# Layer 1's forward stage: the group norm folded into the weights and biases of two small convolutions

**Profile.** One profiled execution on the slowest core, in us unless ns is written; L12 is line 12 of the kernel. 1 busy time (PEld: TensorE's weight loads), 2 busy tenths in 40 slices (PEclk: granted clock), 3 DMA queues, 4 the chain that ended last, 5 costly groups with the idle time before them and its releaser, 6 DMA issues. The chain is left out here.

```text
span 8750.2 us, 134889 instructions
## 1 busy us (share of the span) xinstructions
PE 7205.5 (82%) x50084; PEld 3581.2 (41%) x50084; DVE 6951.7 (79%) x6439; ACT 4038.3 (46%) x6533; POOL 434.8 (5%) x774
## 2 busy tenths in 40 slices
PE   5887888888788888888888889998888838787666
PEld 2344444444444444444444444445323314476222
DVE  7998999999899899989989999994365657433344
ACT  3554554555455455545545545552777732232000
POOL 0000000000000000000000000000022210000000
PEclk9888999999999999999999999998767759898788
DMA  3111222222222122222212221114565535565999
GB/s 105 41 39 51 74 69 60 76 69 68 65 70 73 55 78 73 62 70 73 73 56 77 71 61 46 57 51 124 150 161 144 146 81 136 113 90 79 340 356 338
DMA packets 356234, 879.24 MB, mean 100 GB/s; under 512 B 87342, under 2 KB 148191, under 8 KB 335967
## 3 DMA queue, kind: packets, MB, share of 16 engines
q1 hardware_dynamic: 283998, 598.79, 25.3%
q0 software_dynamic: 52224, 172.28, 7.1%
q10 hardware_dynamic: 19456, 100.68, 2.9%
HBM read 586.06 MB, written 285.47 MB: 100 GB/s over the span
## 5 line engine op out<-in xcount | busy, mean ns | idle before, releaser
L756 DVE SCALAR_TENSOR_TENSOR dwo<-y,wdw,dwo 128x1016 f32<-128x1016 f32 (+1 forms) x4096 | 4903.3, 1269 | 27.1 <-ACT dwo L576 17.7
L312 PE MATMUL py<-xA,wqA 128*128 128x512 f32 (+2 forms) x2640 | 1285.1, 653 | 253.3 <-ACT xB L547 232.9
L567 ACT ACTIVATE y<-py 128x512 f32<-128x512 f32 (+2 forms) x1056 | 589.0, 583 | 1292.7 <-PE py L323 785.0
L667 ACT ACTIVATE sq<-dwo 128x1024 f32<-128x1024 f32 x512 | 541.7, 1058 | 943.5 <-PE pS L375 541.1
L323 PE MATMUL py<-xB,wqB 64*128 64x512 f32 (+2 forms) x2640 | 866.0, 639 | 40.1 <-ACT y L567 25.0
L312 PEld LDWEIGHTS py<-xA,wqA 128*128 128x128 f32 (+1 forms) x2640 | 412.5, 188 | 884.2 <-issue 738.9
L384 PE MATMUL pS<-dwo 48*128 48x128 f32 x8192 | 553.5, 288 | 168.7 <-DVE dwo L756 168.6
L384 PEld LDWEIGHTS pS<-dwo 48*128 48x128 f32 x8192 | 502.6, 196 | 367.8 <-DVE dwo L756 307.8
L1769 PE MATMUL pp<-ct,w2s 96*128 96x512 f32 x768 | 451.9, 751 | 229.6 <-DMA pxA<-x 228.8
L576 ACT ACTIVATE dwo<-y,wdw 128x1024 f32<-128x1024 f32 x512 | 557.6, 1139 | 0.0
L425 PE MATMUL pC<-aT,vT 128*48 128x128 f32 x7680 | 487.7, 281 | 50.7 <-ACT o L637 44.8
(11 more groups left out here) (226 smaller groups left out, 8531.9 us busy)
## 6 DMA issues: line engine op xcount, KB each, us to landing
rA<-x_in SPq DMA_DIRECT2D x138, 512.0 KB, 4.5
x<-rA SPq DMA_DIRECT2D x128, 512.0 KB, 2.8
fxA<-x SPq DMA_DIRECT2D x128, 512.0 KB, 4.4
pxA<-x SPq DMA_DIRECT2D x64, 1024.0 KB, 29.2
out<-pxA ACTq DMA_DIRECT2D x64, 1024.0 KB, 9.5
xA<-x_in SPq DMA_DIRECT2D x112, 512.0 KB, 4.0
sA<-x_in POOLq DMA_DIRECT2D x112, 512.0 KB, 4.2
rB<-x_in SPq DMA_DIRECT2D x276, 128.0 KB, 4.7
```

What stands on the lines that cost most here:

```text
L312: return pe.matmul(out, w, xA[:, s, c * W:(c + k) * W], start=start, stop=not start)
L567: act.activation(y[:, t, r0:r0 + k, :], py[n % 2][:, 0:k * W], ACT.Copy).then_inc(y_moved, 1)
L667: act.activation(sq[:], dwo[:, t].rearrange("p r w -> p (r w)"), ACT.Square).then_inc(sq_ready, 1)
L756: dve.scalar_tensor_tensor(out=out, in0=y[:, t, dh:dh + R, lo + dw - 1:hi + dw - 1], scalar=wdw[:, t, 3 * dh + dw:3 * dh + dw + 1], in1=ou ...
```

**Starting point.**

| | us |
|---|---|
| kernel before, median of 3 runs | 8772.08 (8761.54 to 8776.88) |
| profiled execution, its own time | 8751.77 |
| its span | 8750.2 |
| forward stage, first chunk's matmul to the last row transform | about 905 of the span |
| PE busy over the span | 7205.5 (82%) |
| DVE busy over the span | 6951.7 (79%) |
| ACT busy over the span | 4038.3 (46%) |
| ACT's pass over fxA, one of 128 (median) | 1.205 |
| ACT's pass over fxB, one of 128 (median) | 1.229 |

**Reference program.**

```python
def _gn(v, G=32, eps=1e-5):
    g = v.reshape(B_, G, C_ // G, H_, W_)
    m = jnp.mean(g, axis=(2, 3, 4), keepdims=True)
    s = jnp.var(g, axis=(2, 3, 4), keepdims=True)
    return ((g - m) / jnp.sqrt(s + eps)).reshape(v.shape)
...
x1 = _c1x1(x, conv1_w)
x_0, x_05, x_1 = (x1[:, :C0], x1[:, C0:C1 - C0], x1[:, C1 - C0:C1])
Fre = _frft2d(x_05.astype(C64), angle)
mag, pha = (jnp.abs(Fre), jnp.angle(Fre))
...
fre = jnp.fft.rfft2(x_1)
fm, fp = (jnp.abs(fre), jnp.angle(fre))
...
x_0o = _c1x1(x_0, conv_0_w, conv_0_b)
...
x = x + _L0_conv_ref(_gn(x), ...)
x = x + _L1_conv_ref(_gn(x), ...)
```

**Change tried.** The scale is multiplied into the two sets of weights once per image (VectorE, `wsA` and `wsB`); the shift is multiplied with the unscaled weights by 16 products of one column (PE, `shift`), and what they give is added as the bias when ACT moves the two results out of PSUM. ACT's two passes over x and the semaphore `x_ready` are gone; PE waits for the load itself.

```diff
+    wsA, wsB = sb("w_nA", [CA, 2, PAD]), sb("w_nB", [CB, 2, PAD])
+    bc, bcur = sb("b0s", [128, 1]), sb("f_bias", [128, 2])
...
             def chunk(b, i):
                 s, g = i % 2, b * NCH + i
-                pe.wait_ge(x_ready, g + 1)
+                pe.wait_ge(f_x[i % XS], 32 * (b * (NCH // XS) + i // XS + 1))
...
-                    for half, (wh, x) in enumerate(((w, xA), (v, xB))):
+                    for half, (wh, x) in enumerate(((wsA, xA), (wsB, xB))):
                         for q in range(128 // PAD):
-                            mm = pe.matmul(p[s][q * PAD:(q + 1) * PAD, 0:QP], wh[:], x[:, i % XS, q * QP:(q + 1) * QP],
+                            mm = pe.matmul(p[s][q * PAD:(q + 1) * PAD, 0:QP], wh[:, k, :], x[:, i % XS, q * QP:(q + 1) * QP],
                                            start=(half == 0), stop=(half == 1), skip_group_check=True)
...
+            def shift(b):
+
+                pe.wait_ge(gset, b + 1)
+                for k, (w, v) in enumerate(((w0A, w0B), (wA, wB))):
+                    for half, (wh, g) in enumerate(((w, gcur[:, 2:3]), (v, gcur[0:CB, 3:4]))):
+                        for q in range(128 // PAD):
+                            mm = pe.matmul(pW[q * PAD:(q + 1) * PAD, k:k + 1], wh[:], g, start=(half == 0), stop=(half == 1),
+                                           skip_group_check=True)
+                mm.then_inc(shifted, 1)
+
             def body(b, before):
+                shift(b)
                 for i in range(NCH):
                     chunk(b, i)
...
-            def chunk(b, i):
-                s, g = i % XS, b * NCH + i
-                act.wait_ge(f_x[s], 32 * (b * (NCH // XS) + i // XS + 1))
-                if i == 0:
-                    act.wait_ge(gset, b + 1)
-                act.activation(xA[:, s, :], xA[:, s, :], ACT.Identity, bias=gcur[:, 2:3], scale=gcur[:, 0:1])
-                act.activation(xB[:, s, :], xB[:, s, :], ACT.Identity, bias=gcur[0:CB, 3:4],
-                               scale=gcur[0:CB, 1:2]).then_inc(x_ready, 1)
-
             def move(b, i):
                 s, g = i % 2, b * NCH + i
+                if i == 0:
+                    act.wait_ge(bset, b + 1)
                 act.wait_ge(x0_done, g + 1)
...
-                act.activation(s1[:, s, :], pX[s][:, 0:QP], ACT.Identity, bias=bc[:, 0:1]).then_inc(x0_moved, 1)
+                act.activation(s1[:, s, :], pX[s][:, 0:QP], ACT.Identity, bias=bcur[:, 0:1]).then_inc(x0_moved, 1)
...
-                act.activation(s2[:, s, :], pY[s][:, 0:QP], ACT.Copy).then_inc(x1_moved, 1)
+                act.activation(s2[:, s, :], pY[s][:, 0:QP], ACT.Identity, bias=bcur[:, 1:2]).then_inc(x1_moved, 1)
...
             def body(b, before):
-                chunk(b, 0)
                 for i in range(NCH):
-                    if i + 1 < NCH:
-                        chunk(b, i + 1)
                     move(b, i)
...
-                at_least(dve, x_ready, b * NCH)
-                dve.tensor_copy(gcur[:], g).then_inc(gset, 1)
+                at_least(dve, x1_done, b * NCH)
+                dve.tensor_copy(gcur[:], g).then_inc(gcopied, 1)
+                dve.wait_ge(gcopied, b + 1)
+                for k, (w, v) in enumerate(((w0A, w0B), (wA, wB))):
+                    dve.tensor_scalar(wsA[:, k, :], w[:], gcur[:, 0:1], None, ALU.mult)
+                    mm = dve.tensor_scalar(wsB[:, k, :], v[:], gcur[0:CB, 1:2], None, ALU.mult)
+                mm.then_inc(gset, 1)
+
+                at_least(dve, x1_moved, b * NCH)
+                dve.wait_ge(shifted, b + 1)
+                dve.tensor_tensor(bcur[:, 0:1], pW[:, 0:1], bc[:], ALU.add)
+                dve.tensor_copy(bcur[:, 1:2], pW[:, 1:2]).then_inc(bset, 1)
```

More of the change, by code:

```diff
@@ L1028, in forward @@
     w0A, w0B = sb("w10A", [CA, PAD]), sb("w10B", [CB, PAD])
-    bc = sb("b0s", [128, 1])
+    wsA, wsB = sb("w_nA", [CA, 2, PAD]), sb("w_nB", [CB, 2, PAD])
+    bc, bcur = sb("b0s", [128, 1]), sb("f_bias", [128, 2])
     cols = [sb("colF", [128, 2 * W]), sb("colD", [128, 2 * HF])]
@@ L1052, in forward @@
     f_const, f_x = sem("f_const"), [sem(f"f_x{s}") for s in range(XS)]
-    gset, x_ready = sem("gset"), sem("f_x_ready")
+    gset, shifted, bset = sem("gset"), sem("f_shifted"), sem("f_bset")
     x0_done, x0_moved = sem("x0_done"), sem("x0_moved")
@@ L1118, in chunk @@
                 s, g = i % 2, b * NCH + i
-                pe.wait_ge(x_ready, g + 1)
-                for p, (w, v), done, moved in ((pX, (w0A, w0B), x0_done, x0_moved), (pY, (wA, wB), x1_done, x1_moved)):
+                pe.wait_ge(f_x[i % XS], 32 * (b * (NCH // XS) + i // XS + 1))
+                for k, (p, done, moved) in enumerate(((pX, x0_done, x0_moved), (pY, x1_done, x1_moved))):
                     at_least(pe, moved, g - 1)
-                    for half, (wh, x) in enumerate(((w, xA), (v, xB))):
+                    for half, (wh, x) in enumerate(((wsA, xA), (wsB, xB))):
                         for q in range(128 // PAD):
-                            mm = pe.matmul(p[s][q * PAD:(q + 1) * PAD, 0:QP], wh[:], x[:, i % XS, q * QP:(q + 1) * QP],
+                            mm = pe.matmul(p[s][q * PAD:(q + 1) * PAD, 0:QP], wh[:, k, :], x[:, i % XS, q * QP:(q + 1) * QP],
                                            start=(half == 0), stop=(half == 1), skip_group_check=True)
@@ L1312, in polar @@
                 step(dve.tensor_tensor(ph[:], ph[:], t2[:], ALU.add), 12)
-            pol_r, pol_r2 = sem("pol_r"), sem("pol_r2")
+            pol_r, pol_r2, gcopied = sem("pol_r"), sem("pol_r2"), sem("gcopied")
+            dve.wait_ge(f_const, 16 * len(CONSTS))
+            dve.wait_ge(w_moved, 2)
             def body(b, before):
```

**After the run.** New time over old: 0.9931, so faster.

| kernel | median us (lowest to highest) | ratio to the kernel before, 95% interval |
|---|---|---|
| before, runs beside the changed kernel | 8772.18 (8761.54 to 8797.31) | |
| changed | 8720.33 (8687.69 to 8738.53) | 0.9931 [0.9907, 0.9955] |

The change saves 52 us, 0.7% by the ratio. The profiled execution of the changed kernel took 8721.36 us, with a span of 8719.8 us; that of the kernel before 8751.77 us. Between the two profiles the forward stage, from the first chunk's matmul to the last row transform, went from 944.2 to 885.3 us: 59 us. The spans differ by only 30 us, because parts that the change doesn't touch differ the other way: behind the stage come 1674 us in the one and 1697 us in the other.

A forecast was written before the change was run, and what follows sets the result against it. PE was taken as the engine to feed in the forward stage, held up by waits for ACT's normalised x. Gains of 11 us for seven images and 3 us for the first, about 80 us, gave 8692 us, range 8640 to 8745.

The forecast's parts named there:

- The first wait: At an image's start, PE's 4.33 us wait until ACT's first normalised pair; removing it gains about 3 us an image.
- the full clock of the first chunks: First chunks of an image, no longer preceded by 4 us of idleness, keep PE's full clock: 3 to 5 us.
- The squares and the root: PE's waits behind ACT's three squares and square root of the previous image shrink: 2 to 4 us and 2 us.
- The first image: The first of the images in the forward stage gains 3 us, against 11 us for each of the seven others.
- The middle: Middle of an image gains little: PE full at the low clock, DMA engines full at the full clock, so loads are exposed.
- The slower side: PE's clock stays at 0.50 through all chunks: 117 us an image instead of 113, about 8800 us; slower given 0.05.

**Why the time fell within the forecast range, and which terms of the forecast were wrong.**

Forecast were 8692 us, 80 us less, in a range of 8640 to 8745; measured were 8720 us, 52 us less, ratio 0.9931 [0.9907, 0.9955].

An image's head is the time from the end of the previous image's row transforms to the start of its chunk 5; its middle is the time from there to its first column transform. The heads and middles are means over the seven images that have a predecessor, each in one profiled execution.

**The main cause of the gain.** In the kernel before, ACT's two passes over chunk 2 stood in line behind 8 us of squares, and those over chunk 4 behind 4 us of table load and square root. PE could not start these chunks until the passes were done. This is an image of the kernel before (start and length in us; chunk 1 starts in the first line, chunk 2 at 6736.11, chunk 3 in the line at 6740.77 and chunk 4 in the last):

```profile
6725.20 1.08 PE L1126 MATMUL fpX<-fxA,w10A 128*32 128x256 f32 x8
...
6725.70 2.77 ACT L1238 ACTIVATE sq<-Z 128x3088 f32<-128x3088 f32 x1
...
6728.36 2.77 ACT L1239 ACTIVATE sq<-Z 128x3088 f32<-128x3088 f32 x1
...
6731.03 2.77 ACT L1240 ACTIVATE pab<-Z 128x3088 f32<-128x3088 f32 x1
...
6733.70 1.23 ACT L1190 ACTIVATE fxA<-fxA,gcur 128x1024 f32<-128x1024 f32 x1
...
6734.83 1.23 ACT L1191 ACTIVATE fxB<-fxB,gcur 64x1024 f32<-64x1024 f32 x1
...
6740.77 1.08 PE L1126 MATMUL fpX<-fxA,w10A 128*32 128x256 f32 x8
...
6741.51 1.28 ACT L1246 ACT_TABLE_LOAD   x1
...
6742.81 2.78 ACT L1246 ACTIVATE mgs<-sq 128x3088 f32<-128x3088 f32 x1
...
6745.49 1.23 ACT L1190 ACTIVATE fxA<-fxA,gcur 128x1024 f32<-128x1024 f32 x1
...
6746.62 1.23 ACT L1191 ACTIVATE fxB<-fxB,gcur 64x1024 f32<-64x1024 f32 x1
...
6747.90 1.08 PE L1126 MATMUL fpX<-fxA,w10A 128*32 128x256 f32 x8 [2.41 <-ACT fxB L1191]
```

From chunk 1 to chunk 2 it took 10.9 us and from chunk 3 to chunk 4 7.1 us, instead of 4.7. With the passes over chunks 1 to 15 taken out, and PE still waiting for ACT's passes over chunk 0, both became 4.7 us, while the step from chunk 2 to chunk 3 grew from 4.7 to 6.0 us. The head fell from 35.7 to 28.3 us, and the kernel took 8703.5 us, not to be told from the changed kernel's 8720.3. The changed kernel's own head is 28.0 us: 7 times 7.7 us are 54 of the 59 us that the forward stage lost. With ACT's passes all kept, but only those of chunk 0 waited for, the head was 31.9 us and the kernel took 8750.7 us. So, as long as the first wait stands, 3.8 us of the head come from PE no longer waiting for the passes, and 3.6 us from the time that the passes took on ACT.

**The first wait (forecast: about 3 us an image) and the full clock of the first chunks (3 to 5 us).** This is the step that failed. Both happened: chunk 0 starts 0.6 instead of 4.3 us after the transforms, and three chunks run at the full clock instead of the low one. In the mean they bought 0.3 us, the difference between 28.3 us of head with the first wait put back and 28.0 without it. PE reached the squares earlier and waited there 5.58 us, and ACT waited up to 11.1 us for the two slots of `f_s`, the stored result of the first small convolution. GpSimd issued an image's first such store only once the previous image's 32 stores were out, 9 to 15 us after the row transforms, and it took 9 to 11 us more to land. In the kernel before that store was about as late (issued after 9 to 11 us, 8 to 9 us more to land), but ACT came to its slot later too, and waited only 8.8 us for slots in the whole stage, against 107.8 in the changed kernel. The one image of the seven that has no such 32 stores ahead of it has a head of 23.4 us, the others 25.8 to 31.7. With four slots the head fell to 23.8 us in the mean and the kernel took 8681.2 us; with four slots and the first wait put back the head was 28.0 us again. So the early start is worth about 4 us where the slots allow it, and is given back where they don't. The prediction priced each wait on its own, and did not ask what PE meets next when it arrives earlier; nor did it look at the store.

**The squares and the root (forecast: 2 to 4 and 2 us).** Here lay nearly all the gain of the head, 7.4 us rather than 4 to 6, with the first wait still in place. That the total still fell within the range is in part luck: 6 to 8 us an image were booked for terms that gave 0.3, and a larger gain at the squares and the root made up for some of it.

**The first image (forecast: 3 us).** From its first chunk on it took 99.7 us before and 98.4 us in the changed kernel, but 98.4 to 113.1 us in the changed kernel and its variants, as the clock rose early, late or not at all. So these two executions don't settle this term.

**The middle (forecast: little, because the DMA engines are full at the full clock).** Right in size, 1.3 us an image in this pair of executions, which is less than the clock moves it; wrong in its reason. A chunk at the full clock now takes 2.64 us and not 3.29, PE waited 1.1 us in all for a load in the whole stage, and the DMA engines moved 309 GB/s in such a stretch, where one of the kernel before had shown 292 at a share of 1.03. A share near 1 did not mean that the loads could go no faster. ACT's passes by themselves are enough for the longer time: with them run in chunks 1 to 15 as mere occupation, whose result nobody reads or waits for, a chunk at the full clock took 2.6 to 2.7 us three times and then 3.3 to 3.4 us, ACT being busy 12.00 of 12 us there and the DMA engines 0.60. The freed time gave little here, as few chunks ran at the full clock: in four of the changed kernel's seven images all 11 chunks of the middle ran at 0.50, at 4.7 us each, and the kernel with the mere occupation took 8721.6 us, the changed kernel's time.

**The slower side (forecast: 8800 us, should the clock stay at 0.50).** Its price was 117 us an image at the low clock against 113, and the 113 came from a stage of 905 us. Those 905 us, which the table of before calls the stage up to the last row transform, in fact end with the last chunk's matmuls; to the last row transform it is 944.2 us, or 118 an image, so that by this reckoning there was nothing to lose. The low clock did hold through whole middles, in the kernel before as well: there in two of seven images, in the changed kernel in four, and these four took 114 to 122 us.

On the store's share: the Trainium skill, "DMA: Bandwidth & Descriptors", section "Issuing engines are not separate DMA queues", says that transfers started by any engine run on the same 16 DMA engines and interleave. The trace agrees: from issue to landing the store of f_s, started by GpSimd, took 2.1 us in the median and up to 9.4 us before, 4.2 us and up to 10.7 us after; in the changed kernel's stretch at the full clock the engines were 0.98 busy with x's loads, started by SyncE, and these stores.

What stays open is what raises the clock within an image: in one execution of the changed kernel it rose after 24, 27 and 34 us at 0.50 in three images, and not within 11 chunks of full PE work in four.

**What to carry to other kernels.**

When a wait goes, follow the engine to the next thing that it must wait for (a slot, another engine's block of work, a queue) before its length is booked as gain; here the removal of a 4 us wait gave 0.3 us in the mean, because PE and ACT then waited longer at the next places. Look at what stands in line ahead of the operand, not at how long the operand's own work takes: a chunk's two passes take 1.2 us each, but as those over chunk 2 stood behind 8 us, and those over chunk 4 behind 4 us, of other work on the same engine, taking the passes out gave 7.4 us an image. And where a store's slots are just enough, a faster producer needs more of them in the same change.

**What the runs showed of the hardware.**

The granted clock stayed at 0.50 through 11 chunks on end, 53.6 us, in four of the changed kernel's seven later images (PE busy 52.1 of 53 us in the first of them), and rose after 24 to 34 us at 0.50 in the other three. In an image of the kernel with four slots and spread squares it fell from 1.00 to 0.50 with no wait of PE over 1.2 us ahead of it, PE having been busy for 2.84 and 2.68 of 4 us. Executions of one and the same kernel before ran from 8726 to 8804 us.

GpSimd's issue of a store takes little over half a microsecond (0.57 us), but 32 of them ahead of the next image's first store held it back until 10.6 us after the row transforms' end (6477.15 against 6466.51). Issued behind them, it landed 9.65 us later, where the median of these stores is 4.2 us.
